# Four edits to a gated cross-attention kernel: one tile maximum four steps later, context halves kept in DRAM, maxima in columns, quantising shared by two engines

## The diff under test

Four edits.

1. In masked attention `MAXIMUM` is 10 and not 6. SP's body gets a wait for CT's low half of the next batch and two stores of CT's halves to DRAM at its head, and ACT's outlet of CT waits for the stores of the batch before.
2. Wide attention has no CT granule, no ctx load and no ctx tile. SP loads both halves from DRAM, for a batch two ahead, into two buffers, once the last granules of K and V have been made; PE's K and V granules wait for these loads.
3. In f1a every maximum goes to a column of its own, and one reduction at the end replaces the running ones.
4. In f0d DVE quantises 4 of 6 tiles (1024 columns), ACT the other 2 (512 columns), in its own stream between two widenings.

```diff
-    MUL_G2, BE1_XN, MUL_G1, ADD_XN, ADD_BE2, ADD_B2, MAXIMUM = 0, 7, 10, 11, 1, 14, 6
+    MUL_G2, BE1_XN, MUL_G1, ADD_XN, ADD_BE2, ADD_B2, MAXIMUM = 0, 7, 10, 11, 1, 14, 10
...
                 def body(b):
+                    if b.on(1):
+                        sp.wait_ge(done["CT"], b.at(1)(1, 1))
+                        for half in range(2):
+                            sp.dma_start(cT_dram[half, b.batch(1)], raw(cT[half][:])).then_inc(cT_stored, 16)
...
                     elif m == "CT":
+                        act.wait_ge(cT_stored, at(32, 0))
                         nc.scalar.copy(cT[0][:, :, :], whole(m)).then_inc(hi[m], 1)
...
-    granules = [(0, "K3", 0, 0), (1, "V2", 0, 1), (2, "Q3", 0, 0), (3, "V3", 0, 1), (4, "XT", 1, 0), (5, "CT", 1, 1),
+    granules = [(0, "K3", 0, 0), (1, "V2", 0, 1), (2, "Q3", 0, 0), (3, "V3", 0, 1), (4, "XT", 1, 0),
...
                     if b.on(2):
-                        sp.wait_ge(full["CT"], b.at(0)(1, 1))
-                        sp.dma_start(ctx[:, b.par()], ctx_tiles[b.batch(2)]).then_inc(ctx_loaded[b.par()], 16)
+                        sp.wait_ge(full[LAST_K], b.at(0)(1, 1))
+                        sp.wait_ge(full[LAST_V], b.at(0)(1, 1))
+                        sp.dma_start(raw(cT[0][:, b.par()]), cT_dram[0, b.batch(2)]).then_inc(cT_hi_loaded[b.par()], 16)
+                        sp.dma_start(raw(cT[1][:, b.par()]), cT_dram[1, b.batch(2)]).then_inc(cT_lo_loaded[b.par()], 16)
...
-                    if m == "CT":
-                        pe.wait_ge(ctx_loaded[par], b.alternate(off)(16))
-                        last = transposes(out, ctx[:, par])
+                    if m[0] in "KV":
+                        pe.wait_ge(cT_hi_loaded[par], b.alternate(off)(16))
+                        pe.wait_ge(cT_lo_loaded[par], b.alternate(off)(16))
...
+                    def quantize(n):
+                        if n >= 2:
+                            act.wait_ge(hb_done, n - 1)
+                        nc.scalar.activation(h8[:, n % 2, OWN:IT], h[:, OWN:IT, n * S:(n + 1) * S], ACT.Copy, bias=0.0,
+                                             scale=inv_sh).then_inc(h8_act_done, 1)
+                    quantize(0)
+                    quantize(1)
                     for n in range(B):
                         act.wait_ge(h8_done, n + 1)
+                        act.wait_ge(h8_act_done, n + 1)
                         nc.scalar.copy(hb[:, n % 2], h8[:, n % 2]).then_inc(hb_done, 1)
+                        if n + 2 < B:
+                            quantize(n + 2)
...
-                            nc.vector.tensor_scalar(h8[:, n % 2], h[:, :, (n + 2) * S:(n + 3) * S], inv_sh, None, ALU.mult).then_inc(h8_done, 1)
+                            nc.vector.tensor_scalar(h8[:, n % 2, 0:OWN], h[:, 0:OWN, (n + 2) * S:(n + 3) * S], inv_sh, None, ALU.mult).then_inc(h8_done, 1)
...
                             gated(2 * n + 1)
-                            elif n >= 2:
-                                dve.wait_ge(u_run_done, n - 1)
-                                dve.wait_ge(a_run_done, n - 1)
-                                nc.vector.tensor_tensor(u_running[:], u_running[:], u_max[:, (n - 1) % 2:(n - 1) % 2 + 1],
-                                                        ALU.max).then_inc(u_run_done, 1)
-                                nc.vector.tensor_tensor(a_running[:], a_running[:], a_max[:, (n - 1) % 2], ALU.max).then_inc(a_run_done, 1)
-                            gated_maximum(n, 1)
+                            gated_maximum(2 * n + 1)
...
+                        nc.vector.tensor_reduce(u_last[:], u_max[:], axis=AX.X, op=ALU.max).then_inc(last_done, 1)
+                        nc.vector.tensor_reduce(a_last[:], a_max[:], axis=AX.X, op=ALU.max).then_inc(last_done, 1)
```

More of the change, by code:

```diff
@@ L311, in _ @@
                     sp.wait_ge(xn_stored[par], 16 * (B // 2) + 1)
+                sp.wait_ge(cT_stored, 32 * B + 1)
             @block.tensor
@@ L757, in _ @@
                         nc.vector.tensor_tensor(dst[1][:], stage[name][:], raw(dst[0][:]), ALU.subtract)
-        x, ctx, x_res = t.sb("x", [P, 2, TT, D]), t.sb("ctx", [P, 2, TT, D]), t.sb("x_res", [P, 2, TT, D])
+        x, x_res = t.sb("x", [P, 2, TT, D]), t.sb("x_res", [P, 2, TT, D])
         stats = t.sb("stats", [P, 2, TT, 6])
@@ L791, in wide_attention @@
         t.prime()
-        x_tiles, ctx_tiles, x_out_tiles, xn_out_tiles = (a.rearrange("b (t p) d -> b p t d", p=P)
-                                                         for a in (x_in, ctx_in, x_out, xn_out))
+        x_tiles, x_out_tiles, xn_out_tiles = (a.rearrange("b (t p) d -> b p t d", p=P) for a in (x_in, x_out, xn_out))
         flat = lambda a: a.rearrange("p t d -> p (t d)")
@@ L868, in granule @@
                     elif m[0] == "K":
-                        pe.wait_ge(done["CT"], at(1, 1))
-                        last = project(out, wk, cT, 2 * int(m[1]))
+                        last = project(out, wk, [half[:, par] for half in cT], 2 * int(m[1]))
                     elif m[0] == "V":
-                        pe.wait_ge(done["CT"], at(1, 1))
                         tt, g = int(m[1]) // VG, int(m[1]) % VG
                         c, n = slice(tt * P, (tt + 1) * P), slice(g * 512, (g + 1) * 512)
-                        last = matmul_split(nc, out[:, :], [((cT[0][:, k, c], cT[1][:, k, c]), (wv[0][:, k, n], wv[1][:, k, n]))
+                        last = matmul_split(nc, out[:, :], [((cT[0][:, par, k, c], cT[1][:, par, k, c]), (wv[0][:, k, n], wv[1][:, k, n]))
                                                             for k in range(DT)])
@@ L946, in destination @@
                     return kT[half][:, 2 * int(m[1]):2 * int(m[1]) + 2, :]
-                return (xT if m == "XT" else cT)[half][:, :, :]
+                return xT[half][:, :, :]
             def whole(m):
@@ L958, in outlet @@
                         act.wait_ge(full[LAST_Q], at(1, 0))
-                    elif m == "CT":
-                        act.wait_ge(full[LAST_K], at(1, 0))
-                        act.wait_ge(full[LAST_V], at(1, 0))
                     else:
@@ L1440, in ffn0 @@
             x_loaded, x_stored = ([ti.sem(f"{n}{i}") for i in range(2)] for n in ("x_loaded", "x_stored"))
-            row_done, h8_done, hb_done, full, y_done, x_new_done = (ti.sem(x) for x in (
-                "row_done", "h8_done", "hb_done", "full", "y_done", "x_new_done"))
+            row_done, h8_done, h8_act_done, hb_done, full, y_done, x_new_done = (ti.sem(x) for x in (
+                "row_done", "h8_done", "h8_act_done", "hb_done", "full", "y_done", "x_new_done"))
+            OWN = 4
             x_tiles = x_in.rearrange("b (t p) d -> b p t d", p=P)
@@ L1721, in ffn1 @@
                 xT_loaded = [t.sem(f"xT_loaded{k}") for k in range(2)]
-                full, u_max_done, g16_done, sig_done, s16_done, out_done, a_max_done, u_run_done, a_run_done = (t.sem(x) for x in (
-                    "full", "u_max_done", "g16_done", "sig_done", "s16_done", "out_done", "a_max_done", "u_run_done", "a_run_done"))
+                full, u_max_done, g16_done, sig_done, s16_done, out_done, a_max_done, last_done = (t.sem(x) for x in (
+                    "full", "u_max_done", "g16_done", "sig_done", "s16_done", "out_done", "a_max_done", "last_done"))
                 part = lambda q: big[:, q % 2 * HT:(q % 2 + 1) * HT, tok(q // 2)]
@@ L1973, in program @@
     x1, xn1 = dram("x1", [B, S, D]), dram("xn1", [B, S, D])
+    cT_dram = dram("cT_dram", [2, B, P, DT, S])
     with ExitStack() as ctx:
```

56 lines of the change are left out of this document (19 added, 37 removed).

## What the kernel has to compute

```python
def _L0_xattn_ref(q, k, v, ...):                     # masked attention
    score = jnp.einsum('bhqd,bhkd->bhqk', qh, kh) / scale + mask
    attn = jax.nn.softmax(score, axis=-1)
    z = jnp.einsum('bhqk,bhkd->bhqd', attn, vh)
    ...
    x = layernorm(z @ Wd, g1, be1) + q
    ff = jax.nn.relu(x @ W1 + b1) @ W2 + b2
    return layernorm(ff + x, g2, be2)

def _act_fake_quant(x, clip_factor):                 # FFN of layer 0
    scale = jax.nn.sigmoid(clip_factor) * jnp.max(jnp.abs(x)) / QMAX
    return jnp.clip(_ste_round(x / scale), -QMAX - 1.0, QMAX) * scale

x = x + jnp.tanh(g_xattn[0]) * _L0_xattn_ref(_layernorm(x), ctx_1024, ctx_1024, ...)
x = x + jnp.tanh(g_ffn[0]) * _L0_ffn_ref(_layernorm(x), ...)
x = x + jnp.tanh(g_xattn[1]) * _L1_xattn_ref(_layernorm(x), ctx_1024, ctx_1024, ...)
x = x + jnp.tanh(g_ffn[1]) * _L1_ffn_ref(_layernorm(x), ...)
```

## Baseline

| | |
|---|---|
| time, median of 3 runs | 3906.03 us (3905.98 to 3906.93) |
| the profiled execution | 3910.33 us, span 3908.5 us |
| PE busy | 3547.8 us (91%) |
| PE weight loads | 3043.2 us (78%) |
| ACT busy | 2741.8 us (70%) |
| DVE busy | 2527.1 us (65%) |
| POOL busy | 1582.1 us (40%) |
| mean granted PE clock | 0.966 |

### One profiled run, no edit

One profiled execution on the slowest core, in us unless ns is written; L12 is line 12 of the kernel. 1 busy time (PEld: TensorE's weight loads), 2 busy tenths in 40 slices (PEclk: granted clock), 3 DMA queues, 4 the chain that ended last, 5 costly groups with the idle time before them and its releaser, 6 DMA issues. The chain is left out here.

```text
span 3908.5 us, 88762 instructions
## 1 busy us (share of the span) xinstructions
PE 3547.8 (91%) x30921; PEld 3043.2 (78%) x30931; DVE 2527.1 (65%) x6735; ACT 2741.8 (70%) x6945; POOL 1582.1 (40%) x1904
## 2 busy tenths in 40 slices
PE   5999999999999857499999999999999968887989
PEld 4888888888888723378888888888888848887989
DVE  5666666666666469656566656566566645598866
ACT  6888888888888567366666666666666633487767
POOL 4767777677776512033333333333333330000000
PEclk9999999999999979799999999999999988998999
DMA  2010010100110022500000000000000014432333
GB/s 75 21 42 29 31 39 30 41 29 31 39 31 29 23 82 85 182 20 28 28 28 28 28 28 28 29 28 28 31 29 28 28 39 162 147 108 81 119 110 118
DMA packets 178715, 209.36 MB, mean 54 GB/s; under 512 B 13153, under 2 KB 151137, under 8 KB 178274
## 3 DMA queue, kind: packets, MB, share of 16 engines
q1 hardware_dynamic: 178274, 203.68, 16.3%
HBM read 133.37 MB, written 70.25 MB: 52 GB/s over the span
## 5 line engine op out<-in xcount | busy, mean ns | idle before, releaser
L1117 POOL TENSOR_TENSOR a_probs<-a_exps,a_inv_sums 128x512 f32<-128x512 f32 x512 | 538.8, 1052 | 853.0 <-DVE a_inv_sums L1097 852.6
L677 POOL TENSOR_TENSOR a_probs<-a_exps,a_inv_sums 128x512 f32<-128x512 f32 x512 | 542.8, 1066 | 339.4 <-DVE a_inv_sums L646 337.8
L624 DVE CUSTOM_DVE_ANT_0 a_scores_masked<-a_ps_scores,a_minus_mask 128x256 f32<-128x256 f32 x1024 | 390.9, 419 | 342.1 <-PE a_ps_scores L411 249.6
L992 ACT ACTIVATE a_exps<-a_ps_scores,a_minus_max 128x256 f32<-128x256 f32 x1024 | 479.4, 477 | 160.9 <-DVE a_minus_max L1073 160.9
L537 ACT ACTIVATE a_exps<-a_scores_masked,a_minus_max 128x256 f32<-128x256 f32 x1024 | 516.7, 512 | 66.5 <-DVE a_minus_max L624 65.5
L986 ACT COPY a_pT<-a_ps_pT 128x512 f32<-128x512 f32 x512 | 302.4, 591 | 282.7 <-PE a_ps_pT L933 280.5
L531 ACT COPY a_pT<-a_ps_pT 128x512 f32<-128x512 f32 x512 | 300.7, 587 | 137.3 <-PE a_ps_pT L448 134.0
L1073 DVE TENSOR_REDUCE a_minus_max<-a_ps_scores 128x2 f32<-128x512 f32 x512 | 344.9, 677 | 30.0 <-PE a_ps_scores L898 28.9
L933 PE MATMUL a_ps_pT<-c_ident,a_probs 128*128 128x128 f32 x2048 | 328.2, 283 | 3.4 <-POOL a_probs L1117 3.4
L448 PE MATMUL a_ps_pT<-c_ident,a_probs 128*128 128x128 f32 x2048 | 320.0, 282 | 0.0
L933 PEld LDWEIGHTS a_ps_pT<-c_ident,a_probs 128*128 128x128 f32 x2048 | 219.5, 140 | 87.6 <-issue 47.9
(11 more groups left out here) (347 smaller groups left out, 12275.2 us busy)
## 6 DMA issues: line engine op xcount, KB each, us to landing
a_ctx<-in_ctx SPq DMA_DIRECT2D x64, 256.0 KB, 3.3
x<-a_x_new SPq DMA_DIRECT2D x64, 256.0 KB, 2.1
xn<-a_xn_new SPq DMA_DIRECT2D x64, 256.0 KB, 2.1
f1u_xT_hi<-xT_dram SPq DMA_DIRECT2D x64, 256.0 KB, 2.6
f1u_xT_lo<-xT_dram SPq DMA_DIRECT2D x64, 256.0 KB, 2.9
a_x<-in_x SPq DMA_DIRECT2D x32, 256.0 KB, 3.7
a_x_res<-in_x SPq DMA_DIRECT2D x32, 256.0 KB, 3.0
f0u_xn<-xn SPq DMA_DIRECT2D x16, 512.0 KB, 3.8
```

Source lines behind the costliest of these rows:

```text
L624: nc.vector.tensor_tensor_reduce(out=scores_masked[:, s % MB, qt, :], in0=ps_scores[s % SC][:, qt, :], in1=minus_mask[:, qt, :], scale=1.0 ...
L677: nc.gpsimd.tensor_tensor(probs[:, (STEPS * b.n + s - 1) % PB], exps[:, r % EB], inv_sums[:, r % SB, :].unsqueeze(2).broadcast_to([P, TT, S]),
L992: nc.scalar.activation(exps[:, s % EB, qt, :], ps_scores[(STEPS * b.n + s) % SC][:, qt, :], ACT.Exp, bias=minus_max[:, s % SB, qt:qt + 1], ...
L1117: nc.gpsimd.tensor_tensor(probs[:, r % PB], exps[:, r % EB], inv_sums[:, r % SB, :].unsqueeze(2).broadcast_to([P, TT, S]), ALU.mult).then_ ...
```

## Timing with the edit

About level: a run takes 0.25% less time than it did.

The changed kernel takes 3897.56 us (median of 11 runs, 3893.62 to 3900.18) beside 3906.93 us for the kernel before on the same chips: a ratio of 0.9975, with a 95% interval of 0.9967 to 0.9983. That is 9.4 us, where 15.3 was forecast; the median of 3897.56 lies inside the forecast's own range of 3884 to 3898, by 0.4 us. The profiled execution took 3898.63 us; its span is 11.6 us shorter than that of before.

The account below looks back on a forecast made before the run. PE was taken to bound both attention stages, DVE and ACT to matter in f0d and f1a. Terms 3.8 − 15.9 − 0.8 − 2.4 = −15.3 us took the median from 3906.0 to 3890.7; own range 3884 to 3898.

Parts of the forecast that it names:

- A: Masked attention, tile maximum moved to step 10: stall moves from step 8 to 12, +3.8 us (0 to +7.5).
- The stores of A: Masked attention, two 256 KB context stores per batch on SP's queue: claimed to cost nothing.
- R1: Masked attention: the maximum's new place is hidden, whole 1.18 us stays; −34.2 us, not +3.8; total 3853; chance 0.10.
- R2: Wide attention: PE's remaining wait grows by what the transposes leave, so no gain; total +1.1 us, 3907; chance 0.14.
- R3: Masked attention, steps 8 to 10: a late operand loses the 1.18 us; +41.8 us, total +22.7, 3929; chance 0.06.
- R4: f1a: the tiny operations cost their lengths, so the gain is 9.0 us, not 0.8; total 3882; chance 0.04.
- R5: f0d: ACT's quantising costs 0.93 us, stage slower, +4.3 us in place of −2.4; total 3897; chance 0.04.
- B: Wide attention, context halves from DRAM: four PE transposes go, 0.53 us a batch; −15.9 us with +0.5 at the start.
- C: f1a, maxima in columns: two tiny DVE operations go, lying mostly under the product's end; −0.8 us (0 to −4.3).
- D: f0d, a third of quantising on ACT: batch 2.245 to 2.16 us, ACT the bound; −2.4 us (−3.8 to +4.3).

## Looking back

### Why the prediction was right or wrong, step by step

**A, the step at which it failed.** The forecast was +3.8 with bounds of 0 and 7.5; masked attention became 10.2 us longer. The stall moved as forecast: the scores of step 8 come 1.18 earlier (step 6 to 8: 4.77 us, it was 5.95), the stall moves to step 12 (step 10 to 12: 4.82, it was 3.37), part is regained behind it (4.47 for 4.70, then 5.56 for 5.47), and a batch is 0.12 longer (40.75 for 40.63), 0.13 forecast. 28 × 0.12 is 3.3 us. (At 540.65 shows the read that ends head 10's minimum, and not Q's low half. Both start at that time, so the reading stands; a reciprocal of 0.15 us lies between Q's low half and the next minimum.)

```profile
540.65 0.69 DVE L578 TENSOR_TENSOR a_qT_lo<-a_ps_misc,a_qT_hi 128x512 fp32r<-128x512 f32 x1
```

The sum took for granted that a stall costs its own length. A stall of 1.43 us in place of 1.11 costs more: in three batches PE came out of it at the lower clock and lost 1.6 us each, 4.8 in all; the runs that lengthen and fill the gap show that as the cause. The last 2 us lie at the two ends of the stage. The first full batch began 0.4 us later (146.1 for 145.7), which is within the spread: it began between 145.3 and 147.8 in the runs without products in the gap. The stretch behind the last batch's first scores was 1.7 longer. The last batch makes no K for a next one, so less work covers the maximum there; the scores of step 12, before and after:

```profile
1312.86 0.39 PE L411 MATMUL a_ps_scores<-a_k_blocks_hi,a_qT_lo 32*128 32x256 f32 x2 [1.36 <-DVE a_minus_max L624]
...
1322.25 0.58 PE L416 MATMUL a_ps_scores<-a_k_blocks_hi,a_qT_lo 32*128 32x256 f32 x2 [2.81 <-DVE a_minus_max L630]
```

The gap is 2.81 us for 1.36, and from step 12 to 14 the batch took 7.10 us for 6.01, at a granted clock of 0.58 for 0.72; step 8 gave back 0.65.

**The stores of A** cost nothing, as forecast.

**R1** was refuted at step 10 and came true at steps 7 and 15, with 34.2 and 34.6 us where it had 34.2. The prediction said that a place is hidden if something else ends last there; it did not go through the table for a place where that is so, though the gaps were in the trace. Of the others, R2 and R3 did not come (a wide batch is 0.53 shorter, and no new wait stands between steps 8 and 12), nor did R4 and R5 (1 to 2 us for the tiny operations, 0.72 for ACT's quantising).

**B** was right in its main term: 0.53 a batch, 47.60 to 47.07, with no new wait. The first scores came 0.6 us later behind f0d, 0.5 forecast, but this agreement says nothing: the same code has 51.1 to 52.2 us there from run to run. What was not foreseen is that the first batch, which fills the pipeline, gained 3.2 us (40.47 to 37.30 from its first scores to those of the next). In the kernel before, PE had a gap of 1.79 us in it ahead of the scores at 1684.90, and the products behind it ran slow (granted clock 0.55 from 1686.2 to 1690.0). The same products before and after:

```profile
1686.53 3.44 PE L923 MATMUL a_ps_z<-a_pT,a_v 128*64 128x256 f32 x16
...
1689.56 1.95 PE L928 MATMUL a_ps_z<-a_pT,a_v 128*64 128x256 f32 x16
```

In the changed kernel the gap at this place is 0.30 us, with one of 0.51 ahead of the scores before it, and the clock is 1.00 in the whole batch. The two other kernels here with the wide attention of before have 40.4 and 40.5 us for this batch as well. The last batch with what follows took 1.1 longer (68.7 for 67.6), so the stage gave 17.8 and not 15.9.

**C** was right in its mechanism: 1.0 for 0.8, of which the batches give 0.4 (5.26 to 5.245 each) and the ends of the stage the rest. By "VectorE: DVE Perf Modes" (Terms, DRAIN) in the Trainium skill the two operations would have cost 9 us, an estimate of 30 × 0.30; putting them back cost 1 to 2 (182.9 where the kernels with columns took 181.1 to 182.0). In the runs an operation that reads what the one ahead writes starts after that one's end (0.98 us from start to start, for 0.95 of length), and an independent one before it (0.85 to 0.87). The measurement decides against the 9 us.

**D**, the term that was too small. The pieces were close: ACT's share costs 0.72 us (0.75 forecast), DVE's 0.744 (0.72), and ACT's loop 2.12 (2.16). The stage gave 5.4 us and not 2.4, more than the bound of 3.8. From the first scaling to the last, a batch took (1614.5 − 1540.3) / 31 = 2.39 us before and (1618.9 − 1550.0) / 31 = 2.22 after, so above the steady 2.245 and 2.12 lay 4.6 and 3.2 us. Before, these are in the main three waits of DVE for late loads of x (1.07, 1.50 and 2.04 us); after, it waits for the stores that free its buffer as well. 31 × 0.125 = 3.9 is the shorter loop and 1.4 the rest. The sum took 28 batches of the steady period for the whole stage. (Its bound of −3.8 should be −4.1, as DVE's chain was put at 2.10 and not 2.11; 5.4 lies outside either.) The rule of "ScalarE: Activation LUTs" (Rules for kernel authors) in the Trainium skill, which keeps a multiply off ACT, would have lost here; with the split into four and two tiles the stage took 75.5 to 77.6 us in every run, beside 81.4 and 81.7 without.

**Not in the sum:** f1b, which no edit touches, took 3.2 us longer. Behind the first wait, which both have, PE waits there for loads of xT's low half four more times, 0.53 to 0.85 us each, 31 or 63 us apart; before, no such wait was above 0.5. Over the kernels run here f1b took 148.9 to 155.1 us with the same code, and the kernel with 148.9 has all four edits. What sets these waits stays open.

So the total came out nearer to no change than forecast: B and D gave 4.9 us more than their terms, A and f1b took 9.6 more. That it still lies in the range is luck in part: A and D missed their bounds on opposite sides, and f1b was in no term.

### What to carry to other kernels

An operation that is moved within an in-order engine should go where the next instruction behind it waits for another engine: read, at each candidate, what ends the wait of that next instruction. Count a stall on PE not only at its length, but look at the granted clock of the stretch behind it as well. And when only part of a change pays, undo each part once: here one number in a table, 10 or 7, was worth 44 us, more than the other three edits together, and at the step chosen it cost about half of what they gave.
